# A graph network kernel: filler matmuls on TensorE, a moved weight split and regrouped expert transposes

## The diff under test

It adds 11 filler matmuls ahead of the wait for the second layer's key weights, 4 ahead of the first half of its second layernorm's transposes, 6 ahead of its first up block, raises those ahead of `down0.0` from 3 to 11, and those ahead of the last expert down product from 1 to 3. The low half of `down1.0` moves from VectorE to GpSimd. GpSimd's `lo` becomes one instruction over 2048 columns in place of four over 512. In layer 1, GpSimd issues 4 pairs of scatters in place of 2 in the query stage and 24 in place of 20 after `wo`. The expert transposes and their evacuation go tile by tile in place of half by half, and TensorE's waits around them are for whole stages instead of single tiles.

```diff
--- before.py
+++ after.py
@@ -52,7 +52,7 @@
 PAIRS = 8
 RING = 4
 DEPTH = 2
-LO_ON_DVE = [f"{kind}{DEPTH - 1}.{fb}" for fb in range(MLP) for kind in ("up", "down") if (kind, fb) != ("up", 0)]
+LO_ON_DVE = [f"{kind}{DEPTH - 1}.{fb}" for fb in range(1, 4) for kind in ("up", "down")]
 LN_EPS = 1e-5
 KERNEL_EPS = 1e-4
 NORMALIZER = DH ** -0.25
@@ -805,6 +805,8 @@
 
             for l in range(DEPTH):
                 for i, (x, w) in enumerate((("q", "wq"), ("k", "wk"))):
+                    if l and i == 1:
+                        keep_busy(JOB[f"k{l}"], 11)
                     w_wait(f"{w}{l}")
                     for j in range(8):
                         if i == 0 and l and j == 2:
@@ -920,10 +922,14 @@
                     if t % 4 == 0:
                         pe.wait_ge(o_split, HEADS * l + HEADS - 1 + t // 4)
                     elif t == 6:
+                        if l:
+                            keep_busy(JOB[f"y2_T{l}"], 4)
                         pe.wait_ge(ln_ready, 5 + 4 * l)
                         half_transposes(f"y2_T{l}", G, 0)
                     token_job(JOB_AT[f"wo{l}", t], op_a, slot_of[f"wo{l}"] % SLOTS, t)
                 for fb in range(MLP):
+                    if l and fb == 0:
+                        keep_busy(JOB[f"up{l}.0"], 6)
                     w_wait(f"up{l}.{fb}")
                     for j in range(8):
                         if fb == 0 and j == 2:
@@ -934,7 +940,7 @@
                         feature_job(JOB_AT[f"up{l}.{fb}", j], op_b, slot_of[f"up{l}.{fb}"] % SLOTS, j % 4, j // 4)
                     w_wait(f"down{l}.{fb}")
                     if l == 0 and fb == 0:
-                        keep_busy(JOB[f"down{l}.{fb}"], 3)
+                        keep_busy(JOB[f"down{l}.{fb}"], 11)
                     for t in range(NT):
                         if t % 4 == 0:
                             pe.wait_ge(hidden, 8 * (MLP * l + fb) + 4 + t)
@@ -1008,10 +1014,10 @@
 
                 if v == 0:
                     keep_busy(JOB[f"hT{v}"], 7)
-                for j in range(FB):
-                    for i in range(visit_tiles(v)):
-                        evacuated(f"u{j}.{v}", i + 1)
-                        n = JOB[f"hT{v}"] + visit_tiles(v) * j + i
+                evacuated(f"u1.{v}", visit_tiles(v))
+                for i in range(visit_tiles(v)):
+                    for j in range(FB):
+                        n = JOB[f"hT{v}"] + FB * i + j
                         open_job(n)
                         for q in range(4):
                             at = slice(j * D + q * P, j * D + (q + 1) * P)
@@ -1024,8 +1030,6 @@
                 lo_wait(pe, b)
                 for i in range(visit_tiles(v)):
                     n = JOB[f"{stage}.{v}"] + i
-                    if v and stage == "g0":
-                        evacuated(f"xT{v}", i + 1)
                     open_job(n)
                     for k in range(NK):
                         x, w = slice(k * P, (k + 1) * P), slice(k * D, (k + 1) * D)
@@ -1036,13 +1040,13 @@
             def down_jobs(v):
 
                 if v == VISITS - 1:
-                    keep_busy(JOB[f"down_e{v}"], 1)
+                    keep_busy(JOB[f"down_e{v}"], 3)
+                evacuated(f"hT{v}", 2 * visit_tiles(v))
                 for fb in range(FB):
                     b = BLOCK_AT[v, "w2", fb]
                     lo_wait(pe, b)
                     for i in range(visit_tiles(v)):
                         n = JOB[f"down_e{v}"] + i
-                        evacuated(f"hT{v}", visit_tiles(v) * fb + i + 1)
                         if fb == 0:
                             open_job(n)
                         for k in range(NK):
@@ -1067,6 +1071,8 @@
                 mm.then_inc(job_full, 1)
             evacuated("xT0", 2)
             for v in range(VISITS):
+                if v:
+                    evacuated(f"xT{v}", visit_tiles(v))
                 hidden_jobs("g0", v, "w1", 0)
                 if v:
                     h_transposes(v - 1)
@@ -1958,8 +1964,6 @@
                         at = slice(m * N + c * HALF, m * N + (c + 1) * HALF)
                         dve.wait_ge(job_act, ACTS[n])
                         dve.tensor_tensor(op_a[:, 1, at], G[:, j, :], op_a[:, 0, at].bitcast(F32), ALU.subtract).then_inc(hidden, 1)
-                        if l and fb == 0 and j == 1:
-                            weight_lo(f"down{l}.0")
                         if l == 0 and j % 2 and j < 7:
                             edge_batch(EARLY_BATCHES + MLP_BATCHES * fb + j // 2)
                         if l + 1 == DEPTH and fb == 0 and j % 4 == 3:
@@ -2435,10 +2439,7 @@
                 else:
                     s = slot_of[name] % SLOTS
                     hi_at, lo_at = W[:, s, 0, :], W[:, s, 1, :]
-                for k in range(NK):
-                    at = slice(k * D, (k + 1) * D)
-                    ins = pool.tensor_tensor(lo_at[:, at], raw[:, r % 2, at], hi_at[:, at].bitcast(F32), ALU.subtract)
-                ins.then_inc(lo_done, 1)
+                pool.tensor_tensor(lo_at, raw[:, r % 2, :], hi_at.bitcast(F32), ALU.subtract).then_inc(lo_done, 1)
 
             link(pool.memset(ident[:, :], 0.0))
             pool.affine_select(out=ident[:, :], in_=ident[:, :], compare_op=ALU.not_equal, fill=1.0, base=0,
@@ -2528,17 +2529,16 @@
                     if name != "wq":
                         lo(f"{name}{l}")
                     if l:
-                        scatter({"wq": 2, "wk": 2, "wv": 17}[name])
+                        scatter({"wq": 4, "wk": 2, "wv": 17}[name])
                 if l == 0:
                     scatter(10)
                     pool.wait_ge(kdiag_ready, 1)
                 lo(f"wo{l}")
-                scatter(20 if l else 14)
+                scatter(24 if l else 14)
                 lo(f"up{l}.0")
                 if l:
                     scatter(6)
-                else:
-                    lo(f"down{l}.0")
+                lo(f"down{l}.0")
                 if l + 1 < DEPTH:
                     projection(l + 1)
                 for fb in range(MLP):
```

## The computation

```python
xn = _layernorm(x)                        # x: 1024 x 512
x = x + gnn(xn, weight, src, dst, edge_weight) + performer(xn, 2 layers)
x = x + sparse_mixer_ffn(_layernorm(x))   # 8 experts, top 2, 512 -> 1024 -> 512, gelu(x@w1) * (x@w3) @ w2
xn = _layernorm(x)
x = x + gcn2(xn, src, dst, 2 layers) + linear_mix(xn)
x = x + nibble_ffn(_layernorm(x))

# one performer layer (heads 8, 256 random features, mlp 4 x 512)
y = layernorm(x); q, k, v = y @ Wq, y @ Wk, y @ Wv
x = x + o(softmax_kernel(q), softmax_kernel(k), v) @ Wo
x = x + gelu(layernorm(x) @ W1 + b1) @ W2 + b2
# gnn: 16384 edges
h = xn @ weight.T; out = segment_sum(edge_weight * h[src], dst)
```

## The kernel as it stood

| | |
|---|---|
| median of 3 runs | 1737.93 us (1732.05 to 1738.57) |
| the profiled execution | 1738.57 us, span 1736.8 us |
| TensorE busy | 1676.6 us (97%) |
| VectorE busy | 1055.0 us (61%) |
| GpSimd busy | 995.2 us (57%) |
| ScalarE busy | 727.8 us (42%) |
| mean granted TensorE clock | 0.99 |

### One profiled run, no edit

How to read it: one execution, slowest core, us unless ns; L and a number is a source line. 1 busy time by engine, 2 the same in 40 slices (tenths; PEclk the granted TensorE clock), 3 DMA queues, 4 the chain that set the end, 5 groups by cost and what they waited for, 6 DMA issues and landing times.

```text
span 1736.8 us, 21221 instructions
## 1 busy us (share of the span) xinstructions
PE 1676.6 (97%) x8363; PEld 1357.0 (78%) x8363; DVE 1055.0 (61%) x1658; ACT 727.8 (42%) x964; POOL 995.2 (57%) x631
## 2 busy tenths in 40 slices
PE   6999999999899999999899999999999999999997
PEld 6777777888777768888778888888888888888873
DVE  7688987999867986443285434334342666342386
ACT  4636644332555754432213655565654221211112
POOL 4548523577688877677804867677666632424312
PEclk9999999999999999999999999999999999999998
DMA  8962121554432223323516877878775502112001
GB/s 272 262 167 26 1 76 37 137 119 86 93 60 25 1 26 49 73 49 49 172 40 245 300 262 254 284 252 278 256 262 187 161 5 73 59 63 73 1 0 49
DMA packets 147666, 212.14 MB, mean 122 GB/s; under 512 B 43724, under 2 KB 60336, under 8 KB 147472
## 3 DMA queue, kind: packets, MB, share of 16 engines
q1 hardware_dynamic: 98464, 176.96, 31.2%
q0 software_dynamic: 43984, 18.84, 9.1%
q10 hardware_dynamic: 5120, 14.99, 2.6%
HBM read 186.69 MB, written 30.08 MB: 125 GB/s over the span
## 4 chain that ended last, share of the span: by engine, by line
PE 58%; POOL 15%; DMA 11%; DVE 9%; issue 4%; ACT 1%; SPq 0%; DVEq 0%; POOLq 0%; ACTq 0%
PE PS L684 16%; PE PS L686 16%; PE PS L685 16%; POOL table_w L2522 6%; POOL table_c L2522 6%; DMA table_w<-edge_add,edge_ix 5%; DMA table_c<-edge_add,edge_ix 4%; POOL W L2440 2%; PE PS L888 2%; PE PS L913 2%; DMA w_row<-in_edge_weight_dram 1%; PE PS L1018 1%; PE PS L727 1%; PE PS L898 1%; PE PS L672 1%
## 5 line engine op out<-in xcount | busy, mean ns | idle before, releaser
L2440 POOL TENSOR_TENSOR W<-raw,W 128x512 fp32r<-128x512 f32 x132 | 177.2, 1479 | 243.7 <-ACT W L1287 243.6
L2522 POOL DMA_INDIRECT table_w<-edge_add,edge_ix x128 | 209.1, 1634 | 96.1 <-DMA table_w<-edge_add,edge_ix 57.2
L2522 POOL DMA_INDIRECT table_c<-edge_add,edge_ix x128 | 210.5, 1645 | 76.5 <-DMA table_c<-edge_add,edge_ix 42.1
L684 PE MATMUL PS<-op_b,W 128*128 128x512 f32 x576 | 226.4, 393 | 6.2 <-POOL W L2440 5.8
L685 PE MATMUL PS<-op_b,W 128*128 128x512 f32 x576 | 224.7, 390 | 0.0
L686 PE MATMUL PS<-op_b,W 128*128 128x512 f32 x576 | 224.7, 390 | 0.0
L684 PE MATMUL PS<-W,op_a 128*128 128x512 f32 x480 | 188.1, 392 | 6.1 <-DVE op_a L1960 3.1
L686 PE MATMUL PS<-W,op_a 128*128 128x512 f32 x480 | 186.8, 389 | 0.0
L685 PE MATMUL PS<-W,op_a 128*128 128x512 f32 x480 | 186.8, 389 | 0.0
L2566 POOL TENSOR_TENSOR W<-raw,W 128x2048 fp32r<-128x2048 f32 x30 | 143.5, 4798 | 44.3 <-ACT W L1543 44.3
L1287 ACT ACTIVATE W<-raw 128x2048 fp32r<-128x2048 f32 x40 | 76.8, 1923 | 165.4 <-PE PS L686 85.7
(11 more groups left out here) (436 smaller groups left out, 3773.4 us busy)
## 6 DMA issues: line engine op xcount, KB each, us to landing
raw<-in_L_ffn_w_dram SPq DMA_DIRECT2D x46, 1024.0 KB, 5.6
raw_e<-in_L_ffn_w_dram SPq DMA_DIRECT2D x22, 1024.0 KB, 6.4
raw_v<-in_L_ffn_w_dram SPq DMA_DIRECT2D x22, 1024.0 KB, 5.3
raw<-in_L_mix_W_dram SPq DMA_DIRECT2D x16, 1024.0 KB, 5.6
raw<-table_c SPq DMA_DIRECT2D x10, 1024.0 KB, 5.1
key_row<-key_dram SPq DMA_DIRECT2D x32, 256.0 KB, 4.0
w_row<-in_edge_weight_dram SPq DMA_DIRECT2D x32, 256.0 KB, 5.3
table_w<-zero POOLq DMA_DIRECT2D x4, 1024.0 KB, 9.0
```

The costliest lines, as they stand in the source:

```text
L684: pe.matmul(ps, lhs_hi, rhs_hi, start=start, stop=False)
L2440: ins = pool.tensor_tensor(lo_at[:, at], raw[:, r % 2, at], hi_at[:, at].bitcast(F32), ALU.subtract)
L2522: pool.indirect_dma_start(out=tb, out_offset=bass.IndirectOffsetOnAxis(ap=edge_ix[:, i, c:c + 1].bitcast(U32), axis=0), in_=edge_add[:, i, ...
```

## Timing with the edit

Change in run time: +1.2%.

The changed kernel takes 1760.62 us (median of four, 1750.88 to 1762.64) against 1738.25 us (1732.05 to 1742.47) for the kernel before: a ratio of 1.0124, 95% interval 1.0102 to 1.0145. That is some 22 us slower. The profiled execution took 1756.47 us, with a span of 1754.7 us, 17.9 us more than the 1736.8 us of before; it is 4 us faster than the median, so the traces account for 17.9 us of the 22.

The account below looks back on a forecast made before the run. TensorE was taken as the limit, busy for 97% of the span where the change acts. Layers and down0.0 +2.5 us and the last visit +1.5 us summed to +4 us, less unseen effects: 1741 us, between 1731 and 1751 us.

Parts of the forecast that it names:

- The waits for whole stages in the experts: Expert part: TensorE hardly waits there, so whole-stage waits give nothing and may cost; no size given for the middle visits.
- the last visit: Last expert visit, nothing lies between: two fillers (+0.9 us) and a longer wait, about +1.5 us together.
- The risk that four evacuations must end within one single-tile product: Experts: whole-stage waits may cost where four evacuations must end within one single-tile up product; no size given.
- TensorE hardly waits in the experts: Expert part: TensorE hardly waits there, and whole-stage waits give nothing; no time put on it.
- Filler costs its length where no wait is: TensorE's queue: 0.43 us a filler call unless it fills a wait; 31 added calls, 13.4 us.
- eats the wait for the low half of the first adjacency block (adj0): Behind layer 1's fillers: filling the 5.8 us wait, partly at 1.2 GHz, gives back 7 us.
- The account for the performer layers: Layer 1 nets +2.1 us; with the eight calls ahead of down0.0 (+0.4 us), +2.5 us.
- The 21 calls of the second layer: Layer 1: 21 filler calls, +9.1 us, stand where the trace has no wait.
- the two more scatter pairs fit in GpSimd's idle 7.68 us: Query stage of layer 1: two more scatter pairs, 3.76 us each, fall into GpSimd's idle 7.68 us.
- adj0 comes no later: Adjacency product: adj0's low half should not come later, though GpSimd takes on down1.0 (+5.05 us).

## Looking back

### Why the prediction was wrong

The forecast was no change to speak of, 1741 us, and the kernel took 1760.62 us. The main cause is the whole-stage waits in the expert part: with that part alone changed, and no filler added, the kernel took 1760.75 us, 1.0119 times the kernel before; with everything but that part changed it took 1741.30 us, 1.0014 times. With the whole change but the waits ahead of gate and down products per tile, it took 1748.21 us, 1.0050 times: those two waits are 13 of the 22 us.

- *The waits for whole stages in the experts: "give nothing; they may cost", about 1.5 us together with the last visit.* This is the step that failed. In the trace the middle visits took 12.0 us more, for which the sum had nothing, and the last visit 2.8 us more (1.0 ahead of its transposes, 1.8 ahead of its down product), for which it had 1.5. The risk that four evacuations must end within one single-tile product was named but left unpriced, though the trace of the kernel before held the price: the last evacuation of a visit's transposed hidden tiles (`h_op`) ended at 1027.60 us and TensorE had started the down product at 1026.47 us, 1.13 us earlier. That difference is the step that came (1.17 us, six times).
- *The inputs were not in the sum at all.* The wait for the transposed inputs (`x_op`) was widened too, ahead of the gate products, where the second tile's evacuation used to be needed only after the first tile's product. That cost 0.7 us seven times; before, that evacuation ended 0.50 us behind TensorE's start (1151.35 against 1150.85 us). With this wait alone put back per tile the kernel took 1754.39 us and its wait for `x_op` was gone.
- *TensorE hardly waits in the experts, so wider waits were given no price.* That it did not wait meant only that each wait ended in time as it stood. The Trainium skill, "Perfetto Trace Analysis", section "Optimizing Tensor Performance", says that independent matmul groups should rotate through PSUM banks so that the evacuation of one overlaps the matmuls of the next. The traces agree: in the kernel before, the visits show no wait of TensorE, and with less of that overlap left they show 12.3 us of them (6.7, 4.8 and 0.8).
- *Filler costs its length where no wait is, 0.43 us a call, and eats the wait for the low half of the first adjacency block (adj0).* The price held, roughly: the busy time of the filler matmuls rose from 73.2 to 88.0 us, 14.8 us for 31 calls or 0.48 us each, some of them at a lower clock. The account for the performer layers came out: 2.5 us forecast, 2.3 us in the trace, where TensorE was 9.7 us later than before ahead of adj0, 3.8 us later at its start and 2.3 us behind it; the 5.8 us wait was gone. With all but the expert part changed the ratio was 1.0014. Without its fillers the changed kernel took 1760.35 us, 1.0109 times, no difference that can be measured.
- *But the waits that the fillers eat are not only those of the trace before.* The 21 calls of the second layer were taken to stand where nothing is waited for. With all added fillers left out, TensorE waited in that layer 6.7 us ahead of the key product, whose low half came later behind more scatters, and 4.6 us ahead of a down product, and not at all for adj0. So what the fillers fill differs from one trace to the next, and that the sum for the layers came out to 0.2 us is partly luck.
- *That the two more scatter pairs fit in GpSimd's idle 7.68 us* held in the profiled execution of the changed kernel, where the low half of the key weights began at 466.21 us against 465.76 us, and did not in the one without the added fillers (472.59 us).
- *That adj0 comes no later* missed by a little: in the changed kernel its low half was done at 851.4 us against 849.5 us. GpSimd had waited 10.41 and 2.63 us for ScalarE ahead of the low halves there, so its own load was not what delayed them. TensorE came to adj0 only at 853.38 us, so it cost nothing.

Why the evacuations ahead of the down products came late was settled by one more change: with ScalarE's 1.9 us copy of a weight block moved behind them and the whole-stage waits kept, the kernel took 1750.56 us, 1.0060 times, and the waits for `h_op` fell from 6.7 us to the 0.6 us of the last visit.

What stays open: with waits per tile again, the new order of the transposes and all fillers, the kernel is still 1.0050 times (1.0026 to 1.0074), some 9 us. Its trace shows 1.6 us of waits for `h_tok`, in the expert part, where the first transpose now waits for both halves; the rest was not taken apart. The changed kernel's trace also lost 2.6 us between the adjacency products and the visits, 1.65 us of them at a lower granted clock, which no term of the sum held.

### What to carry to other kernels

Where an engine shows no waits, look how long before the need each result was ready: put the end of the last producer beside the start of its first consumer. Here a merged wait cost about that difference each time it came round: 1.17 us where it was 1.13 us, 0.7 us where it was 0.50 us. One wait for a whole stage in place of one per tile removes the head start on the first tile, and in a loop of fifteen visits, steps of 0.7 and 1.17 us, thirteen in all, outweighed everything else in this change. When such a wait appears, look at what stands in the queue ahead of the producer: work that nobody needs yet, moved behind it, may remove the wait, as ScalarE's block copy did here. Filler matmuls are judged with the schedule they are put in, not the one they were read from.

### What the runs showed beside

A wait of 5.1 us for VectorE's second-layer normalisation (`L727 <- DVE G`) stands in the profiled executions of the kernel before and of the changed one, and granted clocks of 0.91 from 435 to 475 us with it, but not in those of the six other kernels here, though five of them have the layers of one or the other unchanged: 1.9, 2.2 and 3.2 us in all for that line with the expert part alone, with waits per tile, and with the input wait per tile. A single profile thus carries some 3 to 5 us of chance on this kernel, as wide as several of the terms in the sum; what caused it was not looked into. And where TensorE resumed after a wait of 1.01 us its first matmul took 0.50 us in place of 0.39 us: 1.17 us were lost in all.
